# Cross-attention softmax on transposed scores, with the values in one fp32 matmul

### What is the reference?

```python
def _L0_xattn_ref(latents, context, Wq, Wk, Wv, Wo):
    ...
    hidden = jnp.concatenate([context, latents], axis=1)
    ...
    scores = jnp.einsum('bkgqd,bksd->bkgqs', q, k) * scale
    attn = jax.nn.softmax(scores.astype(jnp.float32), axis=-1).astype(q.dtype)
    out = jnp.einsum('bkgqs,bksd->bkgqd', attn, v)
    ...
    return out @ Wo.T
...
    Wg = dequant_nf4(gate_q, gate_absmax, (M, HD))
    ...
    h = jax.nn.silu(g) * u
    return jnp.einsum('bsm,hm->bsh', h, Wd)
...
x = x + jnp.tanh(g_xattn[0]) * _L0_xattn_ref(_layernorm(x, axis=-1), ctx_4096, ...)
x = x + jnp.tanh(g_ffn[0]) * _L0_ffn_ref(_layernorm(x, axis=-1), ...)
```

### What was edited?

The scores are made transposed, with 128 keys on partitions and 512 queries (two heads of one batch) in columns, in 16 blocks of three positions each; a position covers 256 keys. For the maxima, the leading parts alone are multiplied a second time in the old orientation (four tiles for each block); VectorE takes the maxima, a DMA puts them as a 97th row beside the queries, and a 97th row of ones in the keys subtracts them in the score matmul. Exp writes the probabilities in fp32, and one fp32 matmul of 512 columns multiplies them by the values, whose 97th column of ones gives the sums. The sums go by DMA to 128 partitions, are inverted, and come back by way of DRAM to 96 partitions, where GpSimd divides. The fourth head of a group is moved by DMA. The query projection is 12 matmul sets of 128 rows in place of 16 of 96; three of them stand before the attention. Two dequantization steps stand in each of 48 positions, 28 in the feed-forward stage.

```diff
-TILES = H * RT
+TILES = 4
+BLOCKS = KV * B * 2
+KC = 3
+NCH = BLOCKS * KC
+RING, LAG = 4, 2
...
+MAX_AT = {0: (0, 1), 1: (2, 3), 2: ()}
+COPY_AT, RECIP_AT, NORM_AT, MOVE_AT, SPLIT_AT = (KC - 1 + LAG + i for i in (0, 1, 2, 3, 4))
+def at_block(k, lead):
+    n, rest = divmod(k - lead, KC)
+    return n if not rest and 0 <= n < BLOCKS else None
...
-UNIT_STEPS = [0] * 8 + [1] * 3 + [0] * 4 + [1] * 10
+UNIT_STEPS = [0] * 8 + [1] * 3 + [0] * 4 + [1] * 13
...
-    heavy = {it for it, kind, _, _ in misc_items() if kind == "q"}
-    places += [(("att", it), 2 if it in heavy else 1) for it in range(TILES)]
-    places += [(("ffn", m), 5 if m else 2) for m in range(MT)]
+    places += [(("att", k), 2) for k in range(NCH)]
+    places += [(("ffn", m), 3 if m < 6 else 2) for m in range(MT - 3)]
...
+        qT = [sb(att, f"qT_{s}", [HD + 1, B, 2 * G, SEQ], F32R) for s in ("hi", "lo")]
+        prob = sb(att, "prob", [P, RING, 2, 512], F32)
+        oS = sb(att, "oS", [HD + 1, 2, 512], F32)
+        rB = sb(att, "rB", [HD, 2, 512], F32)
+        oP = sb(att, "oP", [P, OC, SEQ], F32)
+        o3 = sb(att, "o3", [HD, SEQ], F32)
+        oT = [sb(att, f"oT_{s}", [P, 2, OC, SEQ], F32R) for s in ("hi", "lo")]
...
+            def put_row(n):
+                sp.wait_ge(max_done, TILES * (n + 1))
+                sp.dma_start(f32(queries(n, 0, slice(HD, HD + 1))), f32(negmax[:, n % 2, :])).then_inc(row_in[n % 2], 16)
+            def take_sums(n):
+                sp.wait_ge(o_copied, n + 1)
+                if n >= 2:
+                    sp.wait_ge(rden_done, n - 1)
+                sp.dma_start(den[:, n % 2, :], oS[HD:HD + 1, n % 2, :]).then_inc(den_in[n % 2], 16)
+            def spread_reciprocals(n):
+                sp.wait_ge(rden_done, n + 1)
+                if n >= 2:
+                    sp.wait_ge(rB_in[n % 2], 16 * (n // 2))
+                sp.dma_start(sums[n % 2].rearrange("(p i) -> p i", i=TILES), rden[:, n % 2, :]
+                             ).then_inc(sums_out[n % 2], 16)
+                if n >= 2:
+                    sp.wait_ge(o_normed, normed_to(n - 2))
+                sp.wait_ge(sums_out[n % 2], 16 * (n // 2 + 1))
+                sp.dma_start(rB[:, n % 2, :], sums[n % 2:n % 2 + 1].to_broadcast([HD, 512])).then_inc(rB_in[n % 2], 16)
+            def move_last_head(n):
+                sp.wait_ge(o_normed, normed_to(n))
+                for c in range(OC):
+                    sp.dma_start(oP[HD:P, c, :], o3[bass.ts(c, P - HD), :]).then_inc(o3_moved, 16)
...
+            def leading_scores(n, t):
+                g, b, _ = block_of(n)
+                if n == 0 and t == 0:
+                    pe.wait_ge(unit_lo, NU)
+                if n and n % (2 * B) == 0 and t == 0:
+                    pe.wait_ge(misc_free, NM["q", OC * (g + 1) - 1, 0] + 1)
+                if TILES * n + t:
+                    pe.wait_ge(max_done, TILES * n + t)
+                q = queries(n, 0, slice(0, HD)).rearrange("d (p t) -> d p t", t=TILES)[:, :, t]
+                for o, keys in ((bank[:, 4, :], slice(0, 512)), (bank[:, 5, 0:KEYS - 512], slice(512, KEYS))):
+                    mm = pe.matmul(o, q, kT[0][0:HD, g, b, keys], start=True, stop=True)
+                mm.then_inc(mx_done, 1)
+            def scores(k):
+                n, c = divmod(k, KC)
+                g, b, _ = block_of(n)
+                if k >= 2:
+                    pe.wait_ge(exp_done, k - 1)
+                for a in range(2):
+                    o = bank[:, 2 * (k % 2) + a, :]
+                    keys = bass.ts(2 * c + a, P)
+                    pe.matmul(o, kT[0][0:HD, g, b, keys], queries(n, 1, slice(0, HD)), start=True, stop=False)
+                    pe.matmul(o, kT[1][0:HD, g, b, keys], queries(n, 0, slice(0, HD)), start=False, stop=False)
+                    if c == 0 and a == 0:
+                        pe.wait_ge(row_in[n % 2], 16 * (n // 2 + 1))
+                    mm = pe.matmul(o, kT[0][:, g, b, keys], queries(n, 0, ALL), start=False, stop=True)
+                mm.then_inc(st_done, 1)
+            def values(k):
+                n, c = divmod(k, KC)
+                g, b, _ = block_of(n)
+                if c == 0 and n:
+                    pe.wait_ge(o_copied, n)
+                pe.wait_ge(exp_done, k + 1)
+                for a in range(2):
+                    t = 2 * c + a
+                    mm = pe.matmul(bank[0:HD + 1, 6, :], v[:, b * KT + t, g, :], prob[:, k % RING, a, :],
+                                   start=t == 0, stop=t == KT - 1)
                 mm.then_inc(pv_done, 1)
...
+            for t in range(TILES):
+                leading_scores(0, t)
+            for k in range(POSITIONS):
+                following = k // KC + 1
+                tiles = MAX_AT[k % KC] if following < BLOCKS else ()
+                if k < NCH:
+                    scores(k)
+                if tiles:
+                    leading_scores(following, tiles[0])
+                if 0 <= k - LAG < NCH:
+                    values(k - LAG)
+                if tiles:
+                    leading_scores(following, tiles[1])
...
+            def copy_output(n):
+                act.wait_ge(pv_done, KC * (n + 1))
+                if n >= 2:
+                    act.wait_ge(o_normed, normed_to(n - 2))
+                act.copy(oS[:, n % 2, :], bank[0:HD + 1, 6, :]).then_inc(o_copied, 1)
+            def round_output(pair):
+                act.wait_ge(o3_moved, 16 * OC * (pair + 1))
+                if pair >= 2:
+                    g, b = divmod(pair - 2, B)
+                    act.wait_ge(misc_done, NM["wo", g, 2 * b + 1] + 1)
+                act.copy(oT[0][:, pair % 2], oP[:, :, :]).then_inc(o_hi, 1)
...
+            for k in range(POSITIONS):
+                if k < NCH:
+                    act.wait_ge(st_done, k + 1)
+                    if k >= RING:
+                        act.wait_ge(pv_done, k - RING + 1)
+                    s = 2 * (k % 2)
+                    act.activation(prob[:, k % RING], bank[:, s:s + 2, :], ACT.Exp).then_inc(exp_done, 1)
+                n = at_block(k, COPY_AT)
+                if n is not None:
+                    copy_output(n)
+                n = at_block(k, SPLIT_AT)
+                if n is not None and n % 2:
+                    round_output(n // 2)
...
+            def maximum(n, t):
+                dve.wait_ge(mx_done, TILES * n + t + 1)
+                if n >= 2:
+                    dve.wait_ge(row_in[n % 2], 16 * (n // 2))
+                dve.tensor_reduce(negmax[:, n % 2, t:t + 1],
+                                  bank[:, 4:6, :].rearrange("p a n -> p (a n)")[:, 0:KEYS],
+                                  AX.X, ALU.max, negate=True).then_inc(max_done, 1)
+            def invert_sums(n):
+                dve.wait_ge(den_in[n % 2], 16 * (n // 2 + 1))
+                if n >= 2:
+                    dve.wait_ge(sums_out[n % 2], 16 * (n // 2))
+                dve.reciprocal(rden[:, n % 2, :], den[:, n % 2, :]).then_inc(rden_done, 1)
...
+            for t in range(TILES):
+                maximum(0, t)
+            for k in range(POSITIONS):
+                following = k // KC + 1
+                tiles = MAX_AT[k % KC] if following < BLOCKS else ()
+                n = at_block(k, RECIP_AT)
+                if n is not None:
+                    invert_sums(n)
+                if tiles:
+                    maximum(following, tiles[0])
+                dequant_steps(("att", k), slice(0, 1))
+                if tiles:
+                    maximum(following, tiles[1])
+                dequant_steps(("att", k), slice(1, None))
...
+            def normalize_output(n):
+                pool.wait_ge(rB_in[n % 2], 16 * (n // 2 + 1))
+                o, r = (t[0:HD, n % 2, :].rearrange("p (h s) -> p h s", h=2) for t in (oS, rB))
+                if n % 2 == 0:
+                    if n:
+                        pool.wait_ge(o_hi, n // 2)
+                        pool.wait_ge(o_lo, n // 2)
+                    pool.tensor_tensor(oP[0:HD, 0:2, :], o, r, ALU.mult).then_inc(o_normed, 1)
+                else:
+                    pool.tensor_tensor(oP[0:HD, 2, :], o[:, 0, :], r[:, 0, :], ALU.mult).then_inc(o_normed, 1)
+                    if n > 1:
+                        pool.wait_ge(o3_moved, 16 * OC * (n // 2))
+                    pool.tensor_tensor(o3[:, :], o[:, 1, :], r[:, 1, :], ALU.mult).then_inc(o_normed, 1)
+            def rest_of_output(pair):
+                pool.wait_ge(o_hi, pair + 1)
+                pool.tensor_tensor(oT[1][:, pair % 2], oP[:, :, :], f32(oT[0][:, pair % 2]),
+                                   ALU.subtract).then_inc(o_lo, 1)
```

More of the change, by code:

```diff
@@ L22 @@
 OC = G * HD // P
+QU = KV * OC
+POSITIONS = NCH + 10
 F32 = mybir.dt.float32
@@ L59, in nf4_ramps, with block_of @@
     return slope, -NF4[0], ramps
[L62 to L68, removed]
-def misc_items():
[L75 to L80, removed]
-    return sorted(items, key=lambda item: item[0])
+def block_of(n):
```

(161 more changed lines are left out.)

198 lines of the change are left out of this document (61 added, 137 removed).

### What does the profiler show before the change?

The page is one execution under the profiler, slowest core; times in us unless marked ns, Lnnn a source line. Parts: engine busy times, 40 slices in busy tenths (PEclk is TensorE's granted clock), DMA queues, the critical chain, the costliest instruction groups (busy, mean ns, idle before and its releaser), DMA issues.

```text
span 521.4 us, 7191 instructions
## 1 busy us (share of the span) xinstructions
PE 455.3 (87%) x2492; PEld 385.0 (74%) x2492; DVE 439.4 (84%) x626; ACT 325.6 (62%) x573; POOL 272.1 (52%) x173
## 2 busy tenths in 40 slices
PE   5999979879999989999899998877798787686987
PEld 5988857868878878888688887756686666564765
DVE  4699589997888979898978889895599999999663
ACT  5477577886776968777867768642765555544110
POOL 0022249696636776555966357643464455555150
PEclk9999989999999989999999999899899898989799
DMA  7821214413212312323121223140354554453102
GB/s 223 252 70 63 91 53 159 137 61 114 85 62 91 119 66 75 107 76 122 62 107 60 62 98 115 33 181 1 121 183 151 163 188 164 160 173 121 60 33 80
DMA packets 20596, 56.57 MB, mean 108 GB/s; under 512 B 2896, under 2 KB 4944, under 8 KB 20560
## 3 DMA queue, kind: packets, MB, share of 16 engines
q1 hardware_dynamic: 18544, 45.10, 26.1%
q10 hardware_dynamic: 2016, 11.01, 6.2%
HBM read 44.04 MB, written 12.06 MB: 108 GB/s over the span
## 4 chain that ended last, share of the span: by engine, by line
PE 43%; DVE 32%; issue 11%; ACT 9%; DMA 3%; POOL 1%; SPq 0%; DVEq 0%; ACTq 0%; POOLq 0%
DVE acc L724 16%; PE bank L394 12%; PE bank L396 12%; PE bank L395 12%; PE bank L485 6%; DVE probT_lo L784 3%; DVE hT_hi L806 3%; ACT ramp L580 3%; DMA ctx_raw<-in_ctx_t 2%; ACT prob L641 2%; DVE negmax L776 2%; DVE hid L801 1%; ACT oT_hi L633 1%; DVE stats L686 1%; POOL wf_lo L860 1%
## 5 line engine op out<-in xcount | busy, mean ns | idle before, releaser
L866 POOL TENSOR_TENSOR prob<-prob,rinv 128x768 f32<-128x768 f32 x64 | 101.1, 1582 | 51.7 <-DVE rinv L770 50.6
L724 DVE SCALAR_TENSOR_TENSOR acc<-ramp,acc 128x768 f32<-128x768 f32 x94 | 108.6, 1155 | 7.7 <-ACT ramp L580 6.8
L844 POOL TENSOR_TENSOR scale_in<-acc,scale_in 128x768 f32<-128x768 f32 x28 | 52.3, 1867 | 91.1 <-DVE acc L724 91.1
L580 ACT ACTIVATE ramp<-code_in,ramp_bias 128x768 f32<-128x768 int32 x94 | 86.7, 936 | 4.7 <-DVE acc L724 4.7
L485 PE MATMUL bank<-ident,prob 128*128 128x128 f32 x384 | 57.0, 285 | 22.0 <-DVE probT_lo L784 21.2
L724 DVE SCALAR_TENSOR_TENSOR acc<-ramp_deep,acc 128x768 f32<-128x768 f32 x46 | 70.3, 1529 | 4.2 <-DVE acc L724 0.5
L628 ACT CAST probT_hi<-bank 128x384 fp32r<-128x384 f32 x128 | 54.7, 482 | 22.4 <-PE bank L485 22.4
L580 ACT ACTIVATE ramp_deep<-code_in,ramp_bias 128x768 f32<-128x768 int32 x46 | 41.7, 933 | 41.8 <-DVE acc L724 39.8
L641 ACT ACTIVATE prob<-bank,negmax 128x768 f32<-128x768 f32 x64 | 58.0, 906 | 15.1 <-DVE negmax L776 14.7
L784 DVE TENSOR_TENSOR probT_lo<-bank,probT_hi 128x384 fp32r<-128x384 f32 x128 | 64.8, 547 | 1.7 <-ACT probT_hi L628 1.5
L485 PEld LDWEIGHTS bank<-ident,prob 128*128 128x128 f32 x384 | 42.9, 143 | 29.1 <-issue 23.2
(11 more groups left out here) (104 smaller groups left out, 1037.3 us busy)
## 6 DMA issues: line engine op xcount, KB each, us to landing
code_in<-in_codes SPq DMA_DIRECT2D x28, 384.0 KB, 3.2
scale_in<-in_absmax SPq DMA_DIRECT2D x56, 192.0 KB, 3.4
ffn_weights<-scale_in SPq DMA_DIRECT2D x28, 384.0 KB, 2.3
wf_raw<-ffn_weights ACTq DMA_DIRECT2D x14, 768.0 KB, 4.3
wq_raw<-in_wq_t SPq DMA_DIRECT2D x16, 192.0 KB, 2.4
wo_raw<-in_wo_t SPq DMA_DIRECT2D x4, 768.0 KB, 4.4
ctx_raw<-in_ctx_t SPq DMA_DIRECT2D x8, 256.0 KB, 4.7
wkv_raw<-in_wkv_t SPq DMA_DIRECT2D x4, 384.0 KB, 4.0
```

What stands on the lines that cost most here:

```text
L580: act.activation(ramp_at(k), code_in[:, i % 2, :], ACT.Relu, bias=ramp_bias[:, j:j + 1], scale=ramps[j][0]).then_inc(ramp_done, 1)
L724: dve.scalar_tensor_tensor(out=acc[:, i % 2, :], in0=ramp_at(k), scalar=ramps[j][2], in1=acc[:, i % 2, :], op0=ALU.min, op1=ALU.add).then_ ...
L866: pool.tensor_tensor(prob[:, (it - 1) % 3, :], prob[:, (it - 1) % 3, :], rinv[:, it - 1:it].to_broadcast([P, KEYS]), ALU.mult).then_inc(no ...
```

### How fast was the old version?

| what | before |
|---|---|
| time, median of 3 (lowest to highest) | 523.68 us (522.07 to 524.33) |
| profiled execution: span | 521.4 us |
| PE, DVE, ACT, POOL busy | 455.3, 439.4, 325.6, 272.1 us |
| chain that ended last, by engine | PE 43%, DVE 32%, issue 11%, ACT 9%, DMA 3% |
| row maxima on DVE, 64 of 940 ns | 60.1 us |
| division on POOL, 64 of 1582 ns | 101.1 us |
| exp on ACT, 64 of 906 ns | 58.0 us |
| scale_in load, issue to landing | 3.4 us |
| 390 to 500 us of the span: granted TensorE clock | 0.92 of full speed |

### Faster or slower?

Run time went up by 4.0%.

The changed kernel takes 544.38 us (median of 4, 542.99 to 545.68), the kernel before 523.26 us on the same chip: ratio 1.040, 95% interval 1.037 to 1.043. It is slower by 4%, where 487 us was forecast. The profiled execution has a span of 541.2 us.

What follows compares the result with a forecast made beforehand. The prediction took TensorE and VectorE as both nearly full in the attention, and VectorE as pacing the feed-forward until TensorE's floor binds; 523.7 - 24 (attention) + 8 (end chain) - 21 (feed-forward) = 487 us, range 466 to 510.

Steps and rivals of the forecast that it cites:

- Waits for the row of maxima and for the DMA chain give back perhaps 10 us.: Attention, TensorE: new waits take back perhaps 10 us of the some 18 us work and about 18 us split waits saved.
- The rival, one queue that delivers late: Attention: maxima late behind weight chunks, 3.4 us more for each of 16 blocks, 54 us, time 541 us; slower overall 0.07.
- TensorE's work: Attention: transposes, value and projection matmuls go, leading scores (22 us) and 96 fp32 matmuls (75 us) come; some 18 us saved.
- Feed-forward, 21 us saved: Feed-forward: 35 us of steps leave VectorE; TensorE's floor binds at 126 us, clock 0.92, against 150 us; about 21 us saved.
- The sums: Whole kernel: the forecast's additions, attention net 24 us saved, chain 8 us longer, feed-forward 21 us saved, giving 487 us.
- The dequantization moved into the attention, taken as free: Feed-forward: 23 steps of 1.54 us leave VectorE, 35 us; the attention's sum has no cost for them.
- The longer chain at the end, 8 us: End of the attention: the longer chain behind the last block costs some 8 us.

### Why was the prediction wrong?

The main cause of the 4% loss is the order on one DMA queue. The attention's small DMAs (maxima, sums, reciprocals, the last head) were put on the SyncE queue that also carries the dequantization's codes, scales and stores, and each waits there in the program's order for an event of another engine. Code loads came late, GpSimd stood for 90 us at them, and behind that stood the splits that TensorE needs. With the code loads alone issued from ScalarE's queue GpSimd's wait for them fell to 0.4 us and the kernel took 524.76 us in place of 544.38 us; with all of the dequantization's traffic issued there in the attention stage, at steps by which its conditions are met, it took 512.47 us and was faster than before (523.5 us, ratio 0.977, 0.974 to 0.980). The Trainium skill's page DMA: Bandwidth & Descriptors, section Issuing engines are not separate DMA queues, says that issuing from a second engine saves only the time it takes to initiate the DMA, usually small beside the DMA itself. Here it saved waits for semaphores that stand in the issuing engine's order, and the 32 us measured decide.

Point by point:

- *"Waits for the row of maxima and for the DMA chain give back perhaps 10 us."* This step failed, with the code loads behind these DMAs, which the sum put at nothing. The attention was to get 24 us shorter and its end 8 us longer, 289 us in place of 305 us from the first score to the full feed-forward stage; it took 342 us. TensorE's waits in this stretch were 33.6 us before; 18 us less and 10 us more would be about 26 us. They were 72.3 us: 31.6 us for GpSimd's splits, 13.5 us for rows, 11.1 us for maxima, and smaller ones. Its granted clock was 0.88 (75 to 364 us) where the old attention had 0.97. With all of the dequantization's traffic moved, the stretch still took 310 us and the waits 50.2 us, so the 10 us were too few even without the shared queue.
- *The rival, one queue that delivers late, priced at 54 us and part of a chance of 7% for slower.* The queue was the right one, the victim the wrong one. The rows of maxima cost TensorE 13.5 us and not 54 us; the codes, which the price left out, cost more by way of GpSimd's order. That the 541 us of this rival lie near the 544 us measured is luck. With wq's and wo's splits moved to VectorE the kernel took 532.26 us although GpSimd still waited 113 us for codes.
- *TensorE's work.* The values' fp32 matmul was taken at 0.78 us (75 us for 96). The chain that ended last counts 1.72 us for two of them (four records), 0.86 us each, 83 us in all, so 75 us was 8 us too little. The Trainium skill's page FP8 and Floating Point Precision, section TensorE Precision Notes, gives true fp32 four passes; 0.86 us is 3.7 times the 0.23 us of an fp32r matmul of 512 columns, near the four, so the trace agrees if an fp32r matmul takes one. By these prices some 10 us of work were to be saved and not 18. TensorE's busy time does not show it: from the first score to the full feed-forward stage it is 271 us in both kernels, at a lower clock after.
- *Feed-forward, 21 us saved.* Right in kind and nearly in size: 150 to 124 us, 26 us saved. TensorE binds there now, at a clock of 0.99 in place of the 0.92 that was assumed. With the steps shared as before it took 146.5 us again.
- *The sums.* Three steps are added up wrongly: 64 groups of six transposes at 0.58 us are 37 us and not 38, 18 + 18 - 10 us in the attention gives 26 us and not 24, and 126 us against 150 us in the feed-forward stage gives 24 us and not 21. With these the forecast would have been some 482 us, no nearer.
- *The dequantization moved into the attention, taken as free.* Not quite: with 76 steps in the attention again, as before, the stretch shortened by 20 us and the feed-forward stage lengthened by 22 us, and the kernel took 545.14 us. That share does not explain the loss.
- *The start, not in the sum.* The first score stands at 74.8 us in place of 65.7 us. In the first block's stretch, 75 to 100 us, TensorE is busy for 17 of 25 us at a clock of 0.52, since its four maxima come one after another, and then the row by DMA. Both are the same in the run with the traffic moved.
- *The longer chain at the end, 8 us.* From the last score to the full feed-forward stage it takes about 47 us (370 to 417 us) against some 35 us (336 to 371 us): 12 us more, with one wait of 8.5 us for wo_lo in it.

Of the 57 us between forecast and time, 53 us lie between the first score and the full feed-forward stage (342 in place of 289 us) and 9 us in the later start, less 5 us that the feed-forward stage saved beyond the forecast. Moving the traffic took back 32 us, all in the first of these (342 to 310 us). The other 21 us there are spread over the first block, the end, the fp32 matmuls and the chain of maxima and sums; no run took these apart.

### What carries over to other kernels?

A DMA queue whose issues wait for semaphores is an engine with a program of its own: before small, latency-bound DMAs go onto it, ask what stands behind each of their waits, and keep prefetches on a queue that never waits for the consumer. An engine with little to do is not harmless if something urgent stands in its order behind a wait: look at the order, not at the busy share. Moving one late delivery can show the next one on the same queue (with the codes moved or asked for later, GpSimd waited 73 to 82 us for the reciprocals), so take away the shared queue before pricing any single DMA.

### What did the runs show of the hardware?

- TensorE's clock made each late delivery dearer. After TensorE had stood idle for 6.3 us before 130.7 us, matmuls of 512 fp32r columns started 0.43 us apart, and from 137 us on 0.23 us: the lower and the upper of two levels (1.2 and 2.4 GHz), with a mean grant of 0.58 from 131 to 138 us.
- Small DMAs landed late for their size: 2 KB of maxima, sums or reciprocals landed 1.9, 2.4 and 1.7 us after issue (medians), codes of 384 KB after 4.0 us. The way of a block's sums (2.4 us), of the reciprocals to DRAM (1.7 us) and back as rB (4.1 us) sums to 8.2 us before any wait for order. Before the change the codes had landed after 3.2 us, and the stores after 2.3 us in place of 4.0 us.
